# A two-layer graph network: recurrent products of the dense stage from float32 to three fp32r passes

**Profile.** One profiled execution on the slowest core, in us unless ns is written; L12 is line 12 of the kernel. 1 busy time (PEld: TensorE's weight loads), 2 busy tenths in 40 slices (PEclk: granted clock), 3 DMA queues, 4 the chain that ended last, 5 costly groups with the idle time before them and its releaser, 6 DMA issues. The chain is left out here.

```text
span 2544.6 us, 36411 instructions
## 1 busy us (share of the span) xinstructions
PE 2201.1 (87%) x7534; PEld 1251.8 (49%) x7534; DVE 1780.4 (70%) x3112; ACT 1480.1 (58%) x2603; POOL 1639.6 (64%) x1578
## 2 busy tenths in 40 slices
PE   6999999999999999999756666499969996887776
PEld 3554555555555555555433334256645664554444
DVE  5665666766766766666558887589968995666664
ACT  5776787787787787778546666444533443222222
POOL 3345666676676676665388888377747774667765
PEclk9999999999999999999966676699989998898888
DMA  4446555445445444444334444212212221111221
GB/s 120 128 138 117 118 134 137 129 127 140 132 118 149 130 121 140 131 128 133 102 99 134 133 133 131 70 46 55 59 42 50 58 58 50 34 45 48 51 50 39
DMA packets 263787, 251.74 MB, mean 99 GB/s; under 512 B 67112, under 2 KB 203329, under 8 KB 263738
## 3 DMA queue, kind: packets, MB, share of 16 engines
q1 hardware_dynamic: 203490, 206.22, 28.6%
q0 software_dynamic: 59200, 44.60, 8.1%
q10 hardware_dynamic: 1048, 0.40, 0.1%
HBM read 84.79 MB, written 166.80 MB: 99 GB/s over the span
## 5 line engine op out<-in xcount | busy, mean ns | idle before, releaser
L735 POOL TENSOR_TENSOR arena<-arena 128x500 f32<-128x500 f32 x300 | 373.9, 1248 | 376.1 <-ACT arena L1221 355.5
L809 POOL DMA_INDIRECT work<-h_rows,row_stage x300 | 398.5, 1328 | 139.3 <-POOL row_stage L806 70.7
L951 DVE SCALAR_TENSOR_TENSOR bank<-bank,bias_h,arena 128x500 f32<-128x500 f32 x300 | 223.3, 744 | 206.3 <-PE bank L1451 200.0
L1444 PE MATMUL bank<-arena,Whh 128*128 128x500 f32 x600 | 304.1, 589 | 1.5 <-DVE edge_cols L902 0.9
L1449 PE MATMUL bank<-arena,Whh 128*128 128x500 f32 x600 | 302.2, 585 | 0.0
L1451 PE MATMUL bank<-arena,Whh 128*128 128x500 f32 x600 | 301.1, 584 | 1.2 <-DVE arena L966 1.2
L1555 PE MATMUL bank<-work,Wet 128*128 128x500 f32 x600 | 275.5, 604 | 24.5 <-DVE work L1094 24.5
L1216 ACT ACTIVATE arena<-bank,bias_g 128x500 f32<-128x500 f32 x300 | 203.4, 678 | 115.9 <-PE bank L1444 115.5
L1420 PEld LDWEIGHTS bank<-ident,arena 128*125 128x125 f32 x1200 | 177.5, 188 | 145.8 <-issue 136.7
L1335 ACT ACTIVATE step_parts<-arena 128x500 fp32r (+1 forms) x75 | 46.6, 621 | 333.6 <-PE bank L1597 332.7
L1221 ACT ACTIVATE arena<-bank,bias_g 128x500 f32<-128x500 f32 x300 | 203.2, 677 | 59.5 <-PE bank L1449 40.3
(11 more groups left out here) (188 smaller groups left out, 4742.6 us busy)
## 6 DMA issues: line engine op xcount, KB each, us to landing
h_rows<-arena SPq DMA_DIRECT2D x100, 448.0 KB
h_rows<-arena SPq DMA_DIRECT2D x200, 224.0 KB
arena<-in_x SPq DMA_DIRECT2D x100, 224.0 KB
out<-arena SPq DMA_DIRECT2D x100, 224.0 KB
h_rows<-work SPq DMA_DIRECT2D x75, 224.0 KB
work<-slot_type SPq DMA_DIRECT2D x25, 250.0 KB, 4.3
work<-slot_dst SPq DMA_DIRECT2D x24, 250.5 KB, 3.6
h_rows<-zero_rows SPq DMA_DIRECT2D x25, 224.0 KB
```

The costliest lines, as they stand in the source:

```text
L735: p.tensor_tensor(Keep[:, l % 2, :], Zg[:, l % 2, :], Fd[:, par * LANES + l, :] if s == 0 else Hd[:, l, :], ALU.mult).then_inc(d_keep, 1)
L809: p.indirect_dma_start(HG[:, b, j * D:(j + 1) * D], None, h_rows[t], bass.IndirectOffsetOnAxis(ap=row_stage[:, b, 0, j:j + 1], axis=0),).t ...
L951: v.scalar_tensor_tensor(out=n_banks[q % 3], in0=n_banks[q % 3], scalar=bias_h[:, 2:3], in1=Rg[:, b, :], op0=ALU.add, op1=ALU.mult).then_i ...
L1444: m.matmul(r_bank, Whh[:, 0, :], state, start=True, stop=True).then_inc(d_mm, 1)
```

**Timings so far.**

| what | value |
|---|---|
| median of 3 runs | 2553.46 us |
| profiled execution, its time and its span | 2546.41 us, 2544.6 us |
| TensorE busy (share of the span) | 2201.1 us (87%) |
| VectorE, ScalarE, GpSimd busy | 1780.4, 1480.1, 1639.6 us |
| three products of a unit, 600 instructions each | 304.1, 302.2, 301.1 us |
| keep product on GpSimd, 300 of 1248 ns | 373.9 us |
| a high part on ScalarE in the step stage, mean | 621 ns |
| a VectorE operation on two 128x500 tensors (L966), mean | 675 ns |

**Task.**

```python
# x: (50000, 128); 12500 edges; layer 0 is attention over edges, layer 1 a gated recurrent network
h = relu(layernorm(x));  x = x + attention(h, edges)
f = relu(layernorm(x));  h = f
for _ in range(3):
    a = segment_sum((h @ W_et[type] + b_et[type])[src], dst)
    gi, gh = a @ W_ih.T + b_ih, h @ W_hh.T + b_hh      # three gates of 128 each
    r, z = sigmoid(ir + hr), sigmoid(iz + hz)
    n = tanh(in_ + r * hn)
    h = (1 - z) * n + z * h
gate = sigmoid(concat([h, f]) @ i_w.T + i_b)
x = x + gate * (h @ j_w.T + j_b)
```

**Patch.** Features and states get a high part in fp32r, rounded by ScalarE, and a low part, the value minus its high part. The low parts of features are made by VectorE; those of states by VectorE for lanes 0 and 2 and by GpSimd for lanes 1 and 3. Each product of a unit becomes three passes: high weights and low weights on the high part, for r, z and n in turn, then high weights on the low part for all three. The product of the gate with the features is split in the same way; the gate's product with the last state and the readout stay float32.

```diff
+        def state_low(eng, ops, g, i):
+            l = i % LANES
+            eng.wait_ge(d_high, g * (2 * LANES) + (i + 1))
+            ops.tensor_tensor(Hl[:, l, :], Hd[:, l, :], Hh[:, l, :], ALU.subtract).then_inc(d_low[l % 2], 1)
...
 # GpSimd, unit q, after the keep product
+                    if 2 <= q < 2 + 2 * LANES and q % 2:
+                        state_low(pool, p, g, q - 2)
                     if q == STATS_AT + LANES and not last:
                         dense_rstd(g + 1)
...
 # VectorE: unit q
                 if q >= 1:
                     finish_unit(g, par, (q - 1) // LANES, (q - 1) % LANES)
+                if 2 <= q < 2 + 2 * LANES and q % 2 == 0:
+                    state_low(dve, v, g, q - 2)
...
+            def feature_low(g, par, l):
+                lane_no = par * LANES + l
+                dve.wait_ge(d_feat, lane(g, l))
+                v.tensor_tensor(Fl[:, lane_no, :], Fd[:, lane_no, :], Fh[:, lane_no, :],
+                                ALU.subtract).then_inc(d_feat_low, 1)
...
 # ScalarE: features, then unit q
+                a.activation(Fh[:, par * LANES + l, :], banks[6][:, 0:T], ACT.Relu).then_inc(d_feat_high, 1)
                 a.activation(Fd[:, par * LANES + l, :], banks[6][:, 0:T], ACT.Relu).then_inc(d_feat, 1)
...
                 if q >= 1:
                     tanh_of(g, (q - 1) // LANES, (q - 1) % LANES)
+                if 2 <= q < 2 + 2 * LANES:
+                    before = (q - 2) % LANES
+                    act.wait_ge(d_h, unit(g, (q - 2) // LANES, before))
+                    a.activation(Hh[:, before, :], Hd[:, before, :], ACT.Copy).then_inc(d_high, 1)
...
 # TensorE
+            def high_passes(outs, k, high):
+                m.matmul(outs[k], Whh_part[:, 0, k, :], high, start=True, stop=False)
+                m.matmul(outs[k], Whh_part[:, 1, k, :], high, start=False, stop=False)
...
-                        m.matmul(r_bank, Whh[:, 0, :], state, start=True, stop=True).then_inc(d_mm, 1)
+                        high_passes(outs, 0, high)
...
-                        m.matmul(z_banks[b], Whh[:, 1, :], state, start=True, stop=True).then_inc(d_mm, 1)
+                        high_passes(outs, 1, high)
                         need(pe, d_h, g * GU + (q - 2))
-                        m.matmul(n_banks[q % 3], Whh[:, 2, :], state, start=True, stop=True).then_inc(d_mm, 1)
+                        high_passes(outs, 2, high)
+                        if s:
+                            pe.wait_ge(d_low[b], g * LANES + ((s - 1) * 2 + l // 2 + 1))
+                        else:
+                            pe.wait_ge(d_feat_low, lane(g, l))
+                        for k in range(3):
+                            m.matmul(outs[k], Whh_part[:, 0, k, :], low, start=False, stop=True).then_inc(d_mm, 1)
...
-                    m.matmul(r_bank, Wi[:, 1, :], Fd[:, par * LANES + l, :], start=False, stop=True).then_inc(d_mm, 1)
+                    high, low = Fh[:, par * LANES + l, :], Fl[:, par * LANES + l, :]
+                    m.matmul(r_bank, Wi_part[:, 0, :], high, start=False, stop=False)
+                    m.matmul(r_bank, Wi_part[:, 1, :], high, start=False, stop=False)
+                    m.matmul(r_bank, Wi_part[:, 0, :], low, start=False, stop=True).then_inc(d_mm, 1)
```

More of the change, by code:

```diff
@@ L108, in gnn_kernel @@
         Whh_part = sb("Whh_part", [128, 2, 3, D], part)
-        Whh = sb("Whh", [128, 3, D])
+        Wi_part = sb("Wi_part", [128, 2, D], part)
         bias_i = sb("bias_i", [128, 3])
@@ L151, in gnn_kernel @@
         H = arena[:, E:2 * E]
+        with nc.sbuf_tensor("parts", [128, 6 * LANES, T], part) as parts:
+            Hh, Hl = parts[:, 4 * LANES:5 * LANES, :], parts[:, 5 * LANES:6 * LANES, :]
+            Fh, Fl = parts[:, 0:2 * LANES, :], parts[:, 2 * LANES:4 * LANES, :]
         with nc.sbuf_tensor("work_front", [128, WORK - 4 * T], f32), \
@@ L192, in gnn_kernel @@
         XO = carve(P, 2, J * D)
+        Whh = carve(128, 3, D)
         stats = sb("stats", [P, LANES, J, 6])
@@ L300, in gnn_kernel @@
         d_feat = sem("d_feat")
+        d_feat_high = sem("d_feat_high")
+        d_feat_low = sem("d_feat_low")
+        d_high = sem("d_high")
+        d_low = [sem(f"d_low{b}") for b in range(2)]
         parts_ready = sem("parts_ready")
@@ L885, in _ @@
             for whole, high, low in ((Wih[:, :, :], Wih_part[:, 0, :, :], Wih_part[:, 1, :, :]),
-                                     (Whh[:, :, :], Whh_part[:, 0, :, :], Whh_part[:, 1, :, :])):
+                                     (Whh[:, :, :], Whh_part[:, 0, :, :], Whh_part[:, 1, :, :]),
+                                     (Wi[:, 1, :], Wi_part[:, 0, :], Wi_part[:, 1, :])):
                 chain(v.tensor_copy(high, whole))
@@ L921, in group @@
                             residual(g - 1, 1 - par, LANES - 1)
+                            feature_low(g, par, LANES - 1)
                         if STATS_AT <= s * LANES + l < STATS_AT + LANES and not last:
@@ L934, in group @@
                         residual(g, par, l - 1)
+                    if l >= 1 and not last:
+                        feature_low(g + 1, 1 - par, l - 1)
                     if l == 3 and isinstance(g, int) and g == 0:
@@ L966, in finish_unit @@
                 v.tensor_tensor(Hd[:, l, :], Keep[:, b, :], n_bank, ALU.subtract).then_inc(d_h, 1)
+            def feature_low(g, par, l):
[3 more added lines that the diff above has]
+                                ALU.subtract).then_inc(d_feat_low, 1)
+            for l in range(LANES):
+                feature_low(0, 0, l)
             chain(v.tensor_copy(bet_part[:, 0, :], bet12[:]))
@@ L1427, in group @@
                         b = l % 2
-                        state = Hd[:, l, :] if s else Fd[:, par * LANES + l, :]
                         if s == 0:
-                            pe.wait_ge(d_feat, lane(g, l))
+                            pe.wait_ge(d_feat_high, lane(g, l))
                         else:
-                            pe.wait_ge(d_h, unit(g, s - 1, l))
+                            pe.wait_ge(d_high, g * (2 * LANES) + ((s - 1) * LANES + l + 1))
                             i = (s - 1) * LANES + l
@@ L1439, in group @@
                             turn_out(Hd[:, l, :]).then_inc(d_h_turned, 1)
+                        if s:
+                            high, low = Hh[:, l, :], Hl[:, l, :]
+                        else:
+                            high, low = Fh[:, par * LANES + l, :], Fl[:, par * LANES + l, :]
+                        outs = (r_bank, z_banks[b], n_banks[q % 3])
                         if q:
```

**Effect.** The edit cost 7.5% of the run time.

| what | before | after |
|---|---|---|
| median of the runs | 2552.15 us | 2742.13 us (2740.44 to 2746.84) |
| ratio, 95% interval | | 1.0753 (1.0733 to 1.0772) |
| profiled execution, its time and its span | 2546.41 us, 2544.6 us | 2743.18 us, 2741.4 us |
| first to last keep product (dense stage) | 34.6 to 1247.1 us | 37.0 to 1446.8 us |

The change made the kernel slower by 190 us, and all of it lies in the dense stage: in the profiled executions, whose spans differ by 196.8 us, that stage went from 1212.5 to 1409.8 us, 7.9 us for each of the 25 groups.

The account below looks back on a forecast made before the run. It took TensorE to bound the dense stage, but expected added work and stalls to outweigh its 160 us saving: 2 to 3.6 us more per group, 25 times, about 80 us, giving 2625 us, range 2530 to 2700.

Parts of the forecast that it names:

- the right side: Whole kernel: the change makes it slower, chance 0.75, against faster 0.21 and within 0.2% 0.04.
- the price of VectorE's subtract: Dense stage: eight added VectorE subtracts a group, each priced at about 0.68 us.
- The stall behind the reciprocal deviations: Unit 9: its low part queues on GpSimd behind 5.1 us of reciprocal deviations and a keep product; TensorE stalls 2.5 us.
- that stall: Unit 11, in the twenty groups with table moves: another TensorE stall of about 1 us.
- the sum: Group of the dense stage: 49.7 to 51.3 us against 47.7 before, 25 times, about 80 us more.
- The order, low parts last: Unit's end: three products end within 0.5 us, so sigmoids, tanh and update follow it; no size of its own.
- The saving of 160 us: TensorE, dense stage: a unit falls from 2.52 to about 2.05 us, about 6.5 us a group over 25 groups.
- ScalarE's added work: Dense stage: eight more ScalarE copies and four relus a group, about 0.6 us each.
- the gate phase at a group's end: Two relus before the next lane's transposes and a longer wait for ScalarE: about 1.5 us more.
- the walk: One group followed through the dense stage: 49.7 to 51.3 us, where the same walk gives 47.7 before.
- The way to the faster side: Whole kernel: waits overlap, ScalarE-delayed units absorb the low-part stall, half of TensorE's saving survives: 2475 us; faster 0.21.

**Why the prediction had the right side and too small a size.**

**The main cause.** The change cost 190 us because of the subtracts that make the states' low parts on VectorE and GpSimd. Without them, and so without waits for them, but with all passes kept, the kernel took 2574.9 us instead of 2742.1: 167 of the 190 us. Waiting for their results is the smaller part: with the subtracts left in and TensorE's last passes not waiting for them, it still took 2710.8 us. The other 136 us came back only when the two engines no longer had them to do.

In what follows, a group is four tiles of nodes (lanes) taken through three recurrent steps, a unit is the three products of one tile in one step, and there are 12 units to a group and 25 groups.

**The step that failed: the price of VectorE's subtract.** The prediction gave each 0.68 us, from an operation of the same shape in the trace before, the one that makes the new state. That operation has one operand in PSUM, and the subtract has both in SBUF. In the changed kernel most of the subtracts did take 0.67 us, and 1.04 at most, but the one in unit 2 of a group took 3.85 to 4.52 us in 19 of the 25 groups, and the mean of all is 1.39. GpSimd's products run beside it there: the one issued at 1025.11 us ended 0.55 us after the last of three GpSimd operations that followed each other without a gap (1028.46). With one operand taken from PSUM every subtract took 665 to 670 ns and the kernel 2668.1 us, so that this alone costs 74 us. The Trainium skill states this rule in "SBUF — State Buffer", sections "Who interferes with whom" and "SBUF: two separate sides": a VectorE instruction with two SBUF inputs contends with a GpSimd instruction that reads SBUF, and whichever starts first blocks the other for its whole instruction. The trace agrees that such a subtract is blocked, with 3.90 us against 670 ns at most once an operand was in PSUM, but it stood through three GpSimd instructions in a row and not one.

**The stall behind the reciprocal deviations: right, and about as large as said.** The prediction had TensorE stand 2.5 us at unit 9, because GpSimd makes that unit's low part only after the reciprocal deviations of the next group. The trace has 3.0 to 3.1 us in 24 groups, nearly all of the 75.6 us that TensorE waits for GpSimd's low parts. But with that low part made by VectorE the kernel took 2704.4 us, only 38 less. VectorE was blocked in the new place too (2.64 us for the subtract issued at 910.71), yet that is not why the gain was small: with the blocking ended by an operand in PSUM, the same move was worth 31 us (2668.1 to 2637.4 us). With both repairs TensorE stood at unit 11 instead, 2.1 us in nearly all of the twenty groups in which GpSimd also moves rows of an index table. The prediction had put that stall at about 1 us; in the changed kernel, where the earlier stalls leave GpSimd time, it is nearly absent (five times, 2.3 us in all).

**The clock, left out of the sum.** The sum priced every pass at full clock. The granted clock is 0.92 in the stretch from 660 to 840 us, where it was 1.00: after the 3.07 us stall passes start 0.42 us apart instead of 0.23, and the granted clock of the next three microseconds is 0.50, the lower level, 1.2 of 2.4 GHz. Over 120 to 1200 us it is 0.94 in the changed kernel and 0.99 without the subtracts. What the clock costs by itself no run separates.

**The order, low parts last: right, and small.** The prediction said that with the low parts last all three products of a unit end together, so that the sigmoids, the tanh and the update follow the unit's end. With the subtracts gone, putting each low pass right behind its high passes gave back 24 us (2574.9 to 2550.8), about 1 us a group.

**The saving of 160 us: right as a sum of passes, and worth nothing.** A pass does start 0.23 us after the one before, and the nine of a unit take about 2.1 us. But at best, without the subtracts and with the better order, the kernel only draws level with the one before (2550.8 against 2553.4). Between 120 and 1200 us ScalarE is then busy 915.5 us, where it was 837.5, with its copies and second relus added, and TensorE waits 99.8 us for it where it had waited 8. That ScalarE's added work eats the saving is thus likely, but not shown: no run took that work away, and 19.0 of the 99.8 us stand behind idle stretches of ScalarE of another kind (the last section has them). The prediction also saw the gate phase at a group's end grow, by 1.5 us; it grew by 1.1 (the gate products of the first and the last lane start 11.94 us apart, at 708.63 and 720.57, where before it was 10.82, at 1003.81 and 1014.63).

**The sum and the range.** The prediction walked through a group and got 2 to 3.6 us more; measured are 7.9. The terms that it names, stalls and waits of 2.5, 1 and 1.5 us less 6.5 us saved, come to 1.5 us less; what the walk adds to that has no price of its own, and of what the prediction names, only the order, which measured about 1 us, and ScalarE's added work are left for it. So the right side is owed in part to the stall at unit 9, which was there, and in part to a walk that can't be followed. Missing from it are the blocked subtract, with 74 us, and the slow clock. The way to the faster side, in which half of the saving survives, failed on the subtracts, and without them no saving was left either. How the 167 us divide isn't settled to the end: 74 us for VectorE's blocked subtract and 38 for GpSimd's order alone, 105 together, and 62 more only when the subtracts are gone. In those 62 TensorE's waits at unit 11 are seen (41.8 us between 100 and 1250 us); the rest is not traced.

**What to carry to other kernels.**

Price an operation by a row with its operands in the same memories, not only of its shape: a VectorE operation with two SBUF operands beside a busy GpSimd can last until GpSimd's next pause. Work split off a bound engine is only gained if the engines that make its inputs have room where it is needed. A busy share doesn't show that: before the change VectorE and GpSimd were busy 66% and 65% of the stage, and what cost the time was where in their queues the new work stood. When taking a wait away brings little, take the work away too before the theory is dropped: here the wait alone was worth 31 us, and the wait and the work together 167.

**What the runs showed of the hardware that was not expected.**

GpSimd's back-to-back products leave no gap for a waiting VectorE subtract: three in a row kept it for 3.35 us (1025.11 to 1028.46). Not every GpSimd operation does so: a subtract of 0.67 us (906.79) ran in the midst of the 2.94 us operation on 125x16 (905.56 to 908.50), while one issued at 910.71, during an indirect transfer's 1.31 us (910.21), did not run before the product behind it had ended. The transfer by itself does not hold a subtract: in the changed kernel a features' subtract, with both operands in SBUF, took 0.67 us at 249.59, inside a transfer with no product behind it (249.07 to 250.26).

At the head of each of the ten passes of the loops ScalarE stood idle for 2.36 to 3.29 us with nothing that the profile shows to wait for; TensorE's next unit waited for that r gate. The timeline of the changed kernel:

```profile
1016.65 0.68 ACT L1251 ACTIVATE arena<-bank,bias_g 128x500 f32<-128x500 f32 x1 [2.38 <-issue]
```

Such gaps make 25.0 us over 10 places in the changed kernel, and the kernel before has none at that operation. The larger of the two queues that load instructions moved 1.11 MB there and 0.28 MB before. That the longer loop bodies are reloaded in each pass would fit; no run isolated it.
